# Both ends of a 64-row attention loop rearranged: first norms between products, last norm in its own bank and on chip

## The edit

At the start, VectorE clears `tn_b` and both `q_a` (GpSimd did), and does both sums and the squares of row 0's first norm. GpSimd makes its exponent with a memset and an addition. Constants have three semaphores in place of two, and row 1's input is issued earlier. The norms of rows 1 and 2, the projections and relations of rows 0 and 1 and their evictions are issued alternately. At the end, row 63's output halves use two banks (`MISC_B`, `MISC_A`) without a wait between them. Its norm uses bank `S_BANK`, sums and squares on VectorE, and buffers of its own (`last_...`), among them the result. VectorE copies the norms of rows 62 and 63 from SBUF into the first window of the recurrence (`to_first_window`), in place of the load from DRAM; the waits for all stores ahead of the recurrence are left out on ScalarE, VectorE and GpSimd. `mean_of`, `mean_by_token`, `spread` and `residual` get a parameter for the bank. The initial values `h` and `c` are cleared before the last scale.

```diff
+        last_xs_b, last_xc_b, last_sq_b, last_sqs_b, last_tn_b = sqs1, xc1, q_b[0], q_b[1][:, 0, :], q_b[1]
...
+            def store_norm(n, src=tn_b):
                 wait_alone(sp, tn_ready, count(n, 1, 1))
-                store_steps(n, tn_b, tn_v, tn_stored)
+                store_steps(n, src, tn_v, tn_stored)
             load_x((0, 0))
-            for dst, src in ((mean_w, mean_d), (ident, ident_d), (w_k, wk), (w_v, wv), (w_q, wq)):
+            for dst, src in ((mean_w, mean_d), (ident, ident_d)):
+                sp.dma_start(dst, src).then_inc(norm_consts, 16)
+            sp.dma_start(w_k, wk).then_inc(proj_consts, 16)
+            load_x((0, 1))
+            for dst, src in ((w_v, wv), (w_q, wq)):
                 sp.dma_start(dst, src).then_inc(proj_consts, 16)
             for dst, src in ((rely, rel_y), (relx, rel_x), (mask, mask_d), (w_o, wo), (bo[:], b_out), (gate_bias[:], bias)):
                 sp.dma_start(dst, src).then_inc(consts, 16)
-            load_x((0, 1))
             for buf in k_a:
                 for lo in (D, 3 * D):
                     sp.dma_start(buf[lo:lo + D], onehot_d).then_inc(consts, 16)
-            sp.wait_ge(cleared, 4)
+            sp.wait_ge(cleared, 1)
...
-            store_norm((0, ROWS - 1))
+            store_norm((0, ROWS - 1), last_tn_b)
...
-                if isinstance(win, int) and win == 0:
-                    sp.dma_start(*first_window(slice(EARLY, COLS))).then_inc(tn_loaded[par], 16)
-                else:
-                    sp.dma_start(tn_w[par], tn_d[w].rearrange("p h b c s -> p (h b c) s")).then_inc(tn_loaded[par], 16)
+                sp.dma_start(tn_w[par], tn_d[w].rearrange("p h b c s -> p (h b c) s")).then_inc(tn_loaded[par], 16)
...
-            for win in range(GUESS_W):
+            for win in range(1, GUESS_W):
...
-            pe.wait_ge(proj_consts, 16 * 5)
+            pe.wait_ge(norm_consts, 16 * 2)
             normalise((0, 0))
-            project_row((0, 0))
+            pe.wait_ge(proj_consts, 16 * 3)
+            keys((0, 0), 0)
+            mean1((0, 1))
+            keys((0, 0), 1)
+            values((0, 0), 0)
+            values((0, 0), 1)
+            var1((0, 1))
+            queries((0, 0), 0)
+            queries((0, 0), 1)
+            spread1((0, 1))
             pe.wait_ge(consts, 16 * 10)
-            for odd in range(2):
-                relate((0, 0), odd, ahead=False)
-            normalise((0, 1))
+            relate((0, 0), 0, ahead=False)
+            keys((0, 1), 0)
+            mean1((0, 2))
+            keys((0, 1), 1)
+            relate((0, 0), 1, ahead=False)
             pe.wait_ge(r_evac, HEADS)
-            project_row((0, 1))
-            normalise((0, 2))
-            pe.wait_ge(q_evac, 4)
+            values((0, 1), 0)
+            values((0, 1), 1)
+            var1((0, 2))
+            queries((0, 1), 0)
+            queries((0, 1), 1)
+            spread1((0, 2))
             chain_rows()
             end, past, late = (0, ROWS - 1), (0, ROWS - 2), (0, ROWS - 3)
             turn_probs(end, UNITS - 2)
             spread2(late)
             weigh_values(end, UNITS - 2)
+            mean2(past)
             turn_probs(end, UNITS - 1)
-            mean2(past)
             weigh_values(end, UNITS - 1)
-            output(end, 0)
+            pe.wait_ge(o_evac, DUOS * ROWS)
+            pe.wait_ge(t_ready, 2 * (ROWS - 1))
+            result = o_b[end[1] % 2]
+            for m in range(G):
+                project((MISC_B, MISC_A)[m], w_o, m, lambda kt: result[:, kt, :].rearrange("p (x r c) -> p r x c", x=NB, r=BLK))\
+                    .then_inc(y_ready, 1)
             var2(past)
-            output(end, 1)
+
+            pe.wait_ge(last_xs, 1)
+            mean_of(last_xs_b, S_BANK).then_inc(last_mean, 1)
             spread2(past)
-            mean2(end)
-            var2(end)
-            spread2(end)
+            pe.wait_ge(last_sqs, 1)
+            mean_by_token(0, last_sqs_b, S_BANK).then_inc(last_var, 1)
+            pe.wait_ge(last_rstd, 1)
+            spread(rs1, S_BANK).then_inc(last_wide, 1)
...
-            act.wait_ge(cleared, 4)
-            project_row((0, 0))
-            project_row((0, 1))
-            for h in range(HEADS):
-                place_queries((0, 0), h)
+            keep_keys((0, 0), 0)
+            keep_keys((0, 0), 1)
+            keep_values((0, 0), 0)
+            keep_values((0, 0), 1)
+            keep_queries((0, 0), 0)
+            keep_queries((0, 0), 1)
+            act.wait_ge(cleared, 3)
+            keep_keys((0, 1), 0)
+            place_queries((0, 0), 0)
+            place_queries((0, 0), 1)
+            keep_keys((0, 1), 1)
+            place_queries((0, 0), 2)
+            place_queries((0, 0), 3)
+            keep_values((0, 1), 0)
+            place_queries((0, 0), 4)
+            keep_values((0, 1), 1)
+            place_queries((0, 0), 5)
+            keep_queries((0, 1), 0)
+            place_queries((0, 0), 6)
+            keep_queries((0, 1), 1)
+            place_queries((0, 0), 7)
...
-            act.wait_ge(tn_stored, 64 * ROWS)
...
-            normalise((0, 0))
+            for buf in (tn_b, *q_a):
+                nc.vector.memset(buf, 0.0).then_inc(cleared, 1)
+
+            dve.wait_ge(x_loaded[0], 16)
+            tt(xs, x_p[0][:, 0], x_p[0][:, 1], ALU.add).then_inc(xs1_ready, 1)
+            centre1((0, 0))
+            dve.wait_ge(xc1_ready, 1)
+            tt(sq, xc1, xc1, ALU.mult).then_inc(sq1_ready, 1)
+            dve.wait_ge(sq1_ready, 1)
+            tt(sqs1, sq[:, 0], sq[:, 1], ALU.add).then_inc(sqs1_ready, 1)
+            floor1((0, 0))
+            scale1((0, 0))
+            centre1((0, 1))
+            floor1((0, 1))
+            scale1((0, 1))
             dve.wait_ge(consts, 16 * 10)
-            dve.wait_ge(cleared, 4)
-            for odd in range(2):
-                place_relative((0, 0), odd)
-            normalise((0, 1))
-            normalise((0, 2))
+            dve.wait_ge(cleared, 3)
+            place_relative((0, 0), 0)
+            centre1((0, 2))
+            place_relative((0, 0), 1)
+            floor1((0, 2))
+            scale1((0, 2))
             all_rows(dve, step)
             end, past, late = (0, ROWS - 1), (0, ROWS - 2), (0, ROWS - 3)
             residual(past, 1)
@@ -1065,20 +1103,40 @@
             keep_turned(end, UNITS - 2)
             invert_sums(end, UNITS - 1)
             scale2(late)
+            centre2(past)
             keep_turned(end, UNITS - 1)
-            centre2(past)
             keep_result(end, 3)
             residual(end, 0)
+            residual(end, 1, MISC_A)
+
+            sums = x_r[end[1] % 2]
+            dve.wait_ge(t_ready, 2 * ROWS)
+            tt(last_xs_b, sums[:, 0], sums[:, 1], ALU.add).then_inc(last_xs, 1)
             floor2(past)
-            residual(end, 1)
+            dve.wait_ge(last_mean, 1)
+            tt(last_xc_b, sums, per_half(ps[:, S_BANK, :]), ALU.subtract).then_inc(last_xc, 1)
+            dve.wait_ge(last_xc, 1)
+            tt(last_sq_b, last_xc_b, last_xc_b, ALU.mult).then_inc(last_sq, 1)
+            dve.wait_ge(last_sq, 1)
+            tt(last_sqs_b, last_sq_b[:, 0], last_sq_b[:, 1], ALU.add).then_inc(last_sqs, 1)
             scale2(past)
-            centre2(end)
-            floor2(end)
-            scale2(end)
-
-
-            dve.wait_ge(tn_stored, 64 * ROWS)
-            dve.wait_ge(t_stored, 64 * ROWS)
+
+            def to_first_window(n, src):
+
+                dve.wait_ge(tn_ready, count(n, 1, 1))
+                lo = (NW - GUESS_W) * WS
+                cp(tn_w[0].rearrange("p (h c) s -> p h c s", h=G)[:, :, CPR * n[1]:CPR * n[1] + CPR, :],
+                   src.rearrange("p h (c t) -> p h c t", c=CPR)[:, :, :, lo:lo + WS]).then_inc(tn_loaded[0], 8)
+
+            to_first_window(past, tn_b)
+            nc.vector.memset(h_ring[:, SLOTS - 1, :], 0.0).then_inc(shift_step, 1)
+            nc.vector.memset(c_st, 0.0).then_inc(shift_step, 1)
+            dve.wait_ge(last_var, 1)
+            ts(vs1, ps[:, S_BANK, 0:TILES], EPS_T, None, ALU.add).then_inc(last_floored, 1)
+            dve.wait_ge(last_wide, 1)
+            tt(last_tn_b, last_xc_b, per_half(ps[:, S_BANK, :]), ALU.mult).then_inc(tn_ready, 1)
+            to_first_window(end, last_tn_b)
...
-            nc.gpsimd.memset(minus_half[:], -0.5).then_inc(cleared, 1)
-            for buf in (tn_b, *q_a):
-                nc.gpsimd.memset(buf, 0.0).then_inc(cleared, 1)
-
-            pool.wait_ge(cleared, 4)
+            nc.gpsimd.memset(minus_half[:], -0.25).then_inc(exponent, 1)
+            pool.wait_ge(exponent, 1)
+            nc.gpsimd.tensor_tensor(minus_half[:], minus_half[:], minus_half[:], ALU.add).then_inc(exponent, 1)
+            pool.wait_ge(exponent, 2)
...
-            for n in range(3):
+            invert1((0, 0))
+            for n in range(1, 3):
                 sum1((0, n))
                 square1((0, n))
                 invert1((0, n))
```

(56 more changed lines are left out.)

## The computation

```python
# x: (8, 256, 64, 64). G = 2 halves of 128 channels lie on the partitions.
x = x + local_attention(_ln_c(x), wq, wkv, height_rel, width_rel, w_out, b_out)  # 8x8 blocks, 14x14 key windows, 8 heads
t = tokens(x)                                                                    # 8 sequences of 4096
t = t + lstm(_ln_t(t), U_*, V_*, b_*)                                            # a recurrence over the 4096 tokens

def _ln_c(v, eps=1e-6):
    m = jnp.mean(v, axis=1, keepdims=True)
    s = jnp.var(v, axis=1, keepdims=True)
    return (v - m) / jnp.sqrt(s + eps)
# _ln_t is the same over the channels of a token, eps=1e-5

def step(carry, xs):
    i_t = sigmoid(xi_t + h @ V_i); f_t = sigmoid(xf_t + h @ V_f)
    g_t = tanh(xg_t + h @ V_c);    o_t = sigmoid(xo_t + h @ V_o)
    c_new = h * c + i_t * g_t
    h_new = o_t * tanh(c_new)
```

## The kernel as it stood

| | before |
|---|---|
| median of 3 runs | 4453.27 us |
| the profiled execution's own time | 4451.26 us |
| its span | 4449.4 us |
| TensorE busy | 4294.2 us (97%) |
| ScalarE busy | 2666.7 us (60%) |
| VectorE busy | 2377.9 us (53%) |
| GpSimd busy | 1806.7 us (41%) |

### Profiler output for the unedited kernel

One profiled execution on the slowest core, in us unless ns is written; L12 is line 12 of the kernel. 1 busy time (PEld: TensorE's weight loads), 2 busy tenths in 40 slices (PEclk: granted clock), 3 DMA queues, 4 the chain that ended last, 5 costly groups with the idle time before them and its releaser, 6 DMA issues.

```text
span 4449.4 us, 138639 instructions
## 1 busy us (share of the span) xinstructions
PE 4294.2 (97%) x52160; PEld 3383.8 (76%) x52160; DVE 2377.9 (53%) x4046; ACT 2666.7 (60%) x7799; POOL 1806.7 (41%) x1173
## 2 busy tenths in 40 slices
PE   5999999999999999999999998799999999999998
PEld 3676666676666666766666666699999999999997
DVE  1666666666666666666666666233333333333333
ACT  2777677676776777767767676244444444444443
POOL 2455555555555545555555554101222222222221
PEclk8999999999999999999999999899999999999999
DMA  3455555555555555555555554401022021021100
GB/s 121 131 137 140 132 139 137 131 142 133 133 138 135 138 136 134 143 130 137 135 136 137 134 132 121 142 33 76 0 113 90 24 113 75 38 113 61 52 38 38
DMA packets 737432, 486.09 MB, mean 109 GB/s; under 512 B 548859, under 2 KB 683003, under 8 KB 733309
## 3 DMA queue, kind: packets, MB, share of 16 engines
q1 hardware_dynamic: 737020, 479.59, 38.4%
HBM read 310.92 MB, written 168.57 MB: 108 GB/s over the span
## 4 chain that ended last, share of the span: by engine, by line
PE 95%; issue 2%; POOL 1%; DVE 1%; ACT 1%; POOLq 0%; ACTq 0%; DVEq 0%
PE ps L753 18%; PE ps L744 18%; PE ps L485 15%; PE ps L565 11%; PE ps L555 9%; PE ps L583 6%; PE ps L506 5%; PE ps L531 3%; PE ps L535 3%; PE ps L434 2%; PE ps L439 2%; PE ps L446 1%; ACT arena L840 0%; POOL arena L1198 0%; DVE arena L976 0%
## 5 line engine op out<-in xcount | busy, mean ns | idle before, releaser
L840 ACT ACTIVATE arena<-ps,arena 128x196 f32<-128x196 f32 x2048 | 840.3, 422 | 774.6 <-PE ps L565 585.4
L1198 POOL TENSOR_TENSOR arena<-arena 128x784 f32<-128x784 f32 x512 | 764.2, 1493 | 1254.7 <-DVE arena L982 1251.7
L901 ACT ACTIVATE arena<-ps,gate_bias 128x128 f32<-128x128 f32 x1824 | 569.1, 363 | 850.3 <-PE ps L753 850.3
L753 PEld LDWEIGHTS ps<-arena 128*128 128x128 f32 x7296 | 862.3, 192 | 18.1 <-DVE arena L1099 1.8
L753 PE MATMUL ps<-arena 128*128 128x128 f32 x7296 | 863.8, 275 | 1.9 <-DVE arena L1099 1.6
L744 PE MATMUL ps<-arena 128*128 128x256 f32 x3648 | 840.1, 380 | 13.1 <-issue 13.1
L976 DVE TENSOR_REDUCE arena<-ps 128x4 f32<-128x784 f32 x512 | 499.0, 975 | 485.7 <-PE ps L555 480.6
L744 PEld LDWEIGHTS ps<-arena 128*128 128x128 f32 x3648 | 671.7, 191 | 92.6 <-issue 13.5
L485 PE MATMUL ps<-arena 128*128 128x512 f32 x1536 | 725.4, 602 | 6.4 <-DVE arena L950 2.8
L830 ACT ACTIVATE arena<-arena 32x512 f32<-32x512 f32 x512 | 582.5, 1138 | 9.6
L1091 DVE TENSOR_TENSOR arena<-arena 128x256 f32<-128x256 f32 x304 | 129.3, 425 | 838.0 <-ACT arena L901 838.0
(11 more groups left out here) (58 smaller groups left out, 4238.9 us busy)
## 6 DMA issues: line engine op xcount, KB each, us to landing
arena<-v_scratch SPq DMA_DIRECT2D x1024, 98.0 KB
arena<-in_x SPq DMA_DIRECT2D x128, 512.0 KB, 4.1
arena<-k_scratch SPq DMA_DIRECT2D x256, 225.5 KB, 3.8
arena<-tn_scratch SPq DMA_DIRECT2D x9, 4096.0 KB, 21.4
k_scratch<-arena SPq DMA_DIRECT2D x64, 512.0 KB, 3.8
v_scratch<-arena SPq DMA_DIRECT2D x64, 512.0 KB, 5.0
t_scratch<-arena SPq DMA_DIRECT2D x256, 128.0 KB, 4.2
tn_scratch<-arena SPq DMA_DIRECT2D x256, 128.0 KB, 3.4
```

The source lines that it names most:

```text
L753: last = mm(ps[:, 3 * (r // 2 % 2) + k, lo:lo + COLS], w_h[:, k, kt, P * m:P * m + P], prev[:, kt, :], start=False, stop=(m == G - 1 and k ...
L840: last = copy(probs[u % BUFS][:, s, :], ps[:, S_BANK + s // 2, 256 * (s % 2):256 * (s % 2) + KEYS], ACT.Exp, bias=nmx[u % BUFS][:, s:s + 1 ...
L901: last = nc.scalar.activation(gate[k][:, COLS * m:COLS * m + COLS], ps[:, 3 * (r // 2 % 2) + k, COLS * (G * (r % 2) + m):COLS * (G * (r % ...
L1198: nc.gpsimd.tensor_tensor(probs[u % BUFS], probs[u % BUFS], rc[u % BUFS].unsqueeze(2).to_broadcast([P, HPG, KEYS]), ALU.mult)\
```

## Expected

The prediction took TensorE, 97% busy, to bound the kernel, with gains only where it waits: head 27 to 33 us plus tail 13, 40 to 46 in sum; taking 43 off 4453.3 gave 4410 us, range 4400 to 4427.

## Timing with the edit

Faster: a run takes 1.1% less time than it did.

The changed kernel takes 4401.33 us, the median of four runs (4398.6 to 4410.34), against 4452.42 us of four runs before (4450.6 to 4456.46): a ratio of 0.989, interval 0.9874 to 0.9906. The profiled execution of it is its slowest, 4410.34 us, so the two traces differ by 40.8 us and not by 51.

What follows compares the result with a forecast made beforehand.

Steps and rivals of the forecast that it cites:

- the head: Before row 0's first scores: earlier projections and norms run between products win 27 to 33 us.
- The tail: Between last row and recurrence: the last norm, copied from SBUF, waits for no store; feed near 2810.5, 13 us won.
- the sum of the two ends: Head and tail together: 40 to 46 us off 4453.3, taken as 43.
- First projection: Start of row 0's projections: near 17 us or near 23 in place of 33.03, 10 to 16 us won.
- the upper case: Row 0's first norm: what held GpSimd's first tensor operation until 19.28 also holds the power; projections near 23 us.
- VectorE's first sums: Row 0's first norm: VectorE does the sums on data landing some microseconds in; projections near 17 us if GpSimd is ready.
- From the first relation to the first scores: Head: with norms of rows 1 and 2 between products, about 27 us in place of 47.4, 20 won.
- From the first projection to the first relation: Head: norm products woven into row 0's projection give back about 1 us.
- Row 0's value loads: Row 0: its value loads have less lead, which gives back some 2 us.
- a worse rhythm of all rows: Row loop: value loads against products cost 0.9 us on each of 64 rows (58 us), 4468 us; slower given 0.02.

## Review

### Why the prediction was right, and where its steps were off

**The main cause.** The kernel became 1.1% faster because TensorE stands idle for less time at both ends of the 64 rows. By the traces the head gives 35.9 us: up to the first scores TensorE does the same 298 products, idle for 50.3 us before and 21.0 after, busy for 47.1 and 40.5. The tail gives 13.45. The largest single part is that the norms of rows 1 and 2 now run between products: with the order of TensorE, ScalarE and VectorE ahead of the rows put back, and nothing else, the first scores came at 86.55 us in place of 61.51, 25.0 us later, of which 2.7 came back as a wait that vanished in row 0. Next come the clears moved off GpSimd (with this part alone in the kernel before, the first projection came at 22.68 in place of 33.03 us), and the last rows' norms copied on chip (with the load from DRAM put back the stretch from the early load to the first feed took 33.25 us in place of 18.5, 14.75 more; against runs with as low a clock in that stretch it is 12.0).

**The time.** The prediction took the sum of the two ends, 43 us, to 4410 us, range 4400 to 4427. The median is 4401.33: 51 us faster, inside the range at its low edge. The traces differ by 40.8 us, close to the 43; the profiled execution of the changed kernel was the slowest of its four. That the others had fewer rows at a low clock is argued from the spread, not shown, as only this one has a trace. That the traces come so near the 43 is in part luck: the head less row 0's loss won 33.5 us where 30 stood in the sum, and the other rows lost 6.5 us where nothing stood.

**First projection.** The prediction gave 16.5 to 23 us and took the upper case as GpSimd's first tensor operation holding the power. The time, 22.37, fits that case; its reason does not. GpSimd was past that operation at 11.1 us. What held the chain were VectorE's own clears, from 1.02 to 10.48 us, ahead of the first sum: with the clears of the two query buffers put behind the first norm the first projection came at 16.57. The prediction also put the gain down to VectorE's first sums; with only those given back to GpSimd it came at 23.26, so they are worth 0.9 us while VectorE clears ahead of them. What brought the 10.7 us is that GpSimd starts its first tensor operation 7.9 to 8.7 us after a memset that ends at 1 us, not 10.5 us after clears that end at 8.8 us. Instruction dispatch, a section of the Trainium skill's page "GPSIMD Engine Reference", says that the first call to a freshly loaded kernel of this engine costs about 6 us that no row shows; the gaps here also have no row, but are longer, 7.9 to 10.5 us, and the measured ones count. That they are this same cost is not shown by a run.

**From the first relation to the first scores.** Forecast 27 us in place of 47.4, measured 24.2, so 23.1 us were won and not 20. Of these, 16.1 are idle time of TensorE, 4.1 are row 1's norm products, which moved ahead of the relation, and 2.9 are the same products at a granted clock of 0.93 in place of 0.75. This last part, the clock, was left out.

**From the first projection to the first relation.** Forecast to lose 1 us to the norm's products woven in; it won 2.1 (14.9 in place of 17.0), and this was a miss. TensorE is idle 0.4 us of it in place of 2.8, and the same keys, values and queries run at a granted clock of 1.00 in place of 0.90. One reason is ScalarE's table, which it loads at 0.74 us now. Before, it loaded it between the first keys and their eviction, on which TensorE waited 2.03 us:

```profile
36.71 1.28 ACT L803 ACT_TABLE_LOAD   x1 [36.71 <-PE ps L485]
```

With the order of the three engines put back, the table load stood there again (at 25.91 us) and the stretch took 16.9 us. Both stretches together were forecast to win 19 us and won 25.2.

**Row 0's value loads.** Forecast to give back some 2 us. TensorE waited 2.6 us for them and the row took 2.4 more. This held.

**The tail.** Forecast 13 us by leaving out the wait for the stores; measured 13.45. Its reason holds too: GpSimd turns the first steps 0.2 us behind the copy of the last norm, and with the same shortened chain of the last norm but the load from DRAM, nothing was won, as the stores in pieces of 128 bytes (20 stores of 128 KB, 20848 packets under 512 bytes) drain at about 145 GB/s until 10.0 us past the norm's end. Specifications, a section of the Trainium skill's page "DMA: Bandwidth & Descriptors", asks for at least 512 bytes in a transfer for the full rate. The trace fits it, as the early load ahead of them, in pieces of over 8 KB, runs at over 400 GB/s, but that is a load and not a store. The size of the gain hangs on the clock: in three other runs with this tail, where both halves of the output projection took 6.15 to 6.5 us and not 3.7, it was 21.2 to 21.3 us from early load to feed, 10.7 less than before the change. And the profiled execution had its low clock just ahead of the early load, where it cost 3.3 us: from row 63's first maximum to the first feed the tail won 10.2 us there, and 9.0 to 10.7 in the three others. With the end of the kernel before behind the changed start, and the same low clock ahead of the early load, the stretch from there to the feed took 31.88 us, 13.4 more than after the change. So the 13 us for the mechanism stand; the 3.3 us of low clock ahead of it were in no term.

**What the sum lacked.** A term for the rows themselves. Their code is the same but for the last units of row 63, yet the profiled execution loses 8.9 us there: 2.4 in row 0, 4.7 in rows at a granted clock of 0.96, 3.3 in the end of row 63, less 1.5 of small differences. The slower end that the prediction named, a worse rhythm of all rows, did not come: at full clock every second row took 41.54 us in both traces, and those between 42.7 to 43.7. But a smaller loss stands in every trace with the changed start: rows 1 to 62 took 2619.9 to 2630.1 us in six of them, with five to eight rows at least 1.3 us longer than the same row elsewhere, and 2616.6 and 2616.8 us, with three and four such rows, in the kernel before and in the kernel before with only its clears moved. Whether the change brings this or chance does stays open, as the old start has only these two traces.

### What to carry to other kernels

Ahead of a long pipelined loop look for the engine whose first instruction comes late, and for what stands ahead of it; here a few clears on GpSimd cost more than the placement of the sums. Move such work to an idle engine, but not ahead of that engine's own first link in the chain, and look where the displaced work lands: clears put behind the first norm brought the first projection 5.8 us forward, and the first scores came 1.1 us later. Where a result is stored and read back at once, shortening its computation earns nothing while the queue of stores is what ends last.

### What was not expected of the hardware

GpSimd's first tensor operation starts 7.9 to 8.7 us after its last short memset in seven kernels, and 10.5 us after three long ones in the kernel before, with no wait in the profile, and also while the loads are still busy.

TensorE was granted less than its full clock in single rows of a loop that keeps it busy throughout (41.60 of 41.60 us in the row ahead of one of them): a mean of 0.96 over the row and 1.6 to 2.2 us lost, three times in the trace before and five in the one after. What brings it on stays open. The spread of the times, 4448.7 to 4467.1 us for one kernel, may come from it, but no run here tells, as each kernel has one trace.
